# Splitting the operands of a VectorE scan between SBUF and PSUM, and giving GpSimd a quarter of the sum over states

## The chip, the core and the metric

The kernel runs on one core of a Trainium2 chip. The metric is the device time of one execution in microseconds, the median of several runs. Profiles are of one execution on that core.

## The reference

A block with two branches on the same normalised input of shape (2, 2048, 256): a selective scan (256 channels, 16 states per channel) and a mixture of 8 experts with 2 chosen per token. Cut to the scan, which is all that the change touches:

```
delta = softplus(x @ W_delta.T + delta_bias)
B_sel, C_sel = x @ W_B.T, x @ W_C.T           # each (b, l, 256, 16)
for each step t:
    A_bar = exp(delta_t * A)
    h     = A_bar * h + (A_bar - 1) / A * B_t * x_t
    y_t   = sum over the 16 states of h * C_t
out = x + scan(xn) + moe(xn)
```

## The kernel before

The program has four parts: a prologue (layer norm, transposes, routing), the scan of batch row 0 with the splitting of the expert weights and the scattering of tokens beside it, the experts, and the scan of batch row 1 with the gathering and adding of the expert outputs beside it. Both scans are the function `scan_phase`, with `row` 0 or 1.

A scan goes over 4 chunks of 512 positions. In a chunk there are 32 tiles, `s` = 0 to 31: the channels are cut into two halves `hf` of 128 partitions, and `tile(s)` gives half s // 16 and state n = s % 16. A tile is 128 channels x 512 positions of one state. Three of the four chunks (in row 0 on GpSimd none) are one loop body with the chunk's number in a register; the last one is written out.

For each tile, in the kernel before:

- ScalarE makes a = exp(A delta) (`exp_tile`, L701) into a ring of four buffers, and copies the last column of h for the next chunk (`save_state`, L691).
- TensorE makes B and C of the tile, each as six matmuls of 512 columns into a PSUM bank, two banks for B and two for C (`project`, L934, called by `project_b` and `project_c`).
- VectorE makes u = (a - 1) B (`u_op`, L861), from one SBUF and one PSUM operand into SBUF.
- GpSimd makes u x (L783), from SBUF to SBUF.
- VectorE scans (`scan_op`, L869) with a and u x, both in SBUF; makes h rA C (`hc_op`, L878); and adds that to y in PSUM (`acc_op`, L889), for the last state into `yall` in SBUF.

The order on each engine is written out in its `body`; semaphores with absolute counts tie them together. VectorE's order is `u_op(s)`, `scan_op(s-1)`, `acc_op(s-2)`, `hc_op(s-1)`, so that an operation seldom follows the one it needs. TensorE's is B of s, C of s-1. B of s waits for the u of tile s-2 (the bank's former reader), C of s for the product of tile s-2. Exponentials run three tiles ahead.

Beside the tiles ScalarE does softplus for the next chunk after tile 6 (L89 to L96; TensorE's projection for it stands at s = 3, L76), scales and rounds weight pieces in row 0 (L717, L721) and weights expert outputs in row 1 (L736). GpSimd adds the halves of x (`restore_x`, L767), finishes delta (L793, L798), makes the low part of weight pieces in row 0 (L804), issues indirect DMAs (L810, L832) and adds expert outputs in row 1 (L819, L825). At the end y is turned by eight transposes on TensorE (`turn`, L951) and added to the output on VectorE (`close_op`, L897).

Of the kernel before, what the change touches and what calls it, by code (L numbers as in the profile page):

```python
# [513 lines left out]
def scan_phase(nc, io, keep, banks, ctx, row):  # L514
# [14 lines left out]
    aexp = sb("aexp", [P, AR, CH], F32)  # L529
    ub = sb("ub", [P, 2, CH], F32)  # L530
    uxb = sb("uxb", [P, 2, CH], F32)
    hb = sb("hb", [P, AR, CH], F32)
    hcb = sb("hcb", [P, 2, CH], F32)
    x32 = sb("x32", [P, KC, CH], F32)
    state = sb("state", [P, TILES], F32)
    Bps, Cps, Yps, Ops = banks[0:2], banks[2:4], banks[4:6], banks[6:8]
    xT, WB, WC, A = keep["xT"], keep["WB"], keep["WC"], keep["A"]
# [4 lines left out]
    C_ready = sem("C_ready")  # L542
    u_done = sem("u_done")
    ux_done = sem("ux_done")
    h_done = sem("h_done")
    hc_done = sem("hc_done")
    acc_done = sem("acc_done")
    state_saved = sem("state_saved")
    x32_done = [sem("x32_done0"), sem("x32_done1")]
# [5 lines left out]

    U_CR, UX_CR, H_CR, HC_CR, ACC_CR, ST_CR, D_CR = 2, 1, AR, 2, 1, AR, 1
    AHEAD = AR - 1
    ACCS = TILES - KC
    Z_AT, Z_LOG, D_NEXT, D_HERE = 3, 6, 20, 2
# [122 lines left out]
    def _(act):  # L682
# [6 lines left out]
        def save_state(c, s):  # L689
            act.wait_ge(h_done, c * TILES + (s + 1 + H_CR))  # L690
            nc.scalar.activation(state[:, s:s + 1], hb[:, s % AR, CH - 1:CH], ACT.Copy).then_inc(state_saved, 1)  # L691

        def exp_tile(c, s):

            hf, n = tile(s % TILES)
            if n == 0:
# [43 lines left out]
        def take_y(c, g, last):  # L740

            act.wait_ge(acc_done, (c + (1 if last and g == 0 else 0)) * ACCS + 1)
            act.wait_ge(turned, group_at(c, g, last) + 1)
            nc.scalar.activation(ycur[:, g], yall[:, bass.ds(group_chunk(c, g, last), 1)].squeeze(1), ACT.Copy,
                                 scale=1.0 / (WSCALE * WSCALE)).then_inc(ycur_done, 1)

        for s in range(AHEAD):
            exp_tile(0, s)
        chunks(act, body)

    @block.gpsimd
    def _(pool):
        pool.sem_inc(ux_done, UX_CR)
        pool.sem_inc(delta_done, D_CR)
# [9 lines left out]
        def restore_x(c, hf, products):  # L764

            pool.wait_ge(ux_done, products + 1)
            nc.gpsimd.tensor_tensor(x32[:, hf], chunk(xT, c)[:, 0, hf], chunk(xT, c)[:, 1, hf],  # L767
                                    ALU.add).then_inc(x32_done[hf], 1)

        def body(c, last, final, scatter=()):  # L770
# [76 lines left out]
    def _(dve):  # L847
        v = nc.vector
        dve.sem_inc(u_done, U_CR)  # L849
        dve.sem_inc(h_done, H_CR)  # L850
        dve.sem_inc(hc_done, HC_CR)
        dve.sem_inc(acc_done, ACC_CR)
# [439 lines left out]
```

## Time and profile before

| | us |
|---|---|
| median of 3 runs | 1458.59 (1458.08 to 1458.7) |
| span of the profiled execution | 1459.1 |
| VectorE busy | 1122.0 (77%) |
| TensorE busy | 1220.7 (84%) |
| GpSimd busy | 870.4 (60%) |
| ScalarE busy | 593.4 (41%) |
| mean granted TensorE clock | 0.951 of full speed |

Busy time is the union of an engine's instructions in the one execution profiled. The shares are averages over the four parts, which have different limits: the scans lie at about 98 to 562 us and 998 us to the end, the experts between them.

### The profile page before, as it was taken

How to read it: one execution, taken by the hardware profiler on the slowest of the kernel's cores; microseconds unless marked ns; L12 is line 12 of the kernel's file. 1: busy time of each engine (PE TensorE's matmuls, PEld its weight loads, DVE VectorE, ACT ScalarE, POOL GpSimd, SP SyncE). 2: the span in 40 equal slices, each digit the busy share in tenths (PEclk: the TensorE clock that was granted, in tenths of full speed). 3: DMA queues.
4: the chain of work that ended last, by engine and by line, in shares of the span. 5: the costliest groups of instructions: out<-in, count | busy, mean ns of one | idle time of the engine just before them, and what ended most of it. 6: DMA issues, size and time to landing. Idle time of an engine off the chain costs nothing. (4 is left out here: it accounts for less than half of the span.)

```text
span 1459.1 us, 23731 instructions
## 1 busy us (share of the span) xinstructions
PE 1220.7 (84%) x7674; PEld 727.2 (50%) x7674; DVE 1122.0 (77%) x1357; ACT 593.4 (41%) x1128; POOL 870.4 (60%) x582
## 2 busy tenths in 40 slices
PE   1668888878879776999999999999888878888775
PEld 0533333333333324899989999995333333333332
DVE  6869999999999995334334334336999999999998
ACT  3735425425434533444444444443532532532331
POOL 3639979979988983010010010015978978988975
PEclk9569999999999998999999999999999999999998
DMA  6672312321321325777777777762102101101100
GB/s 208 220 243 80 133 70 83 112 93 53 137 97 47 112 101 182 257 244 256 257 243 258 257 243 258 257 200 89 40 15 61 36 18 58 40 18 54 37 11 30
DMA packets 89546, 189.84 MB, mean 130 GB/s; under 512 B 13249, under 2 KB 63937, under 8 KB 79521
## 3 DMA queue, kind: packets, MB, share of 16 engines
q1 hardware_dynamic: 75872, 126.56, 26.2%
q0 software_dynamic: 13632, 62.80, 13.2%
q8 instruction: 18, 0.29, 0.1%
q14 instruction: 24, 0.19, 0.0%
HBM read 139.52 MB, written 49.81 MB: 130 GB/s over the span
## 5 line engine op out<-in xcount | busy, mean ns | idle before, releaser
L783 POOL TENSOR_TENSOR uxb<-ub,x 128x512 f32<-128x512 f32 x256 | 466.9, 1825 | 100.3 <-DVE ub L861 97.1
L934 PE MATMUL bank<-k_xT,k_WC 128*128 (+1 forms) x1536 | 388.2, 390 | 150.8 <-DVE hcb L878 130.3
L869 DVE TENSOR_TENSOR_SCAN hb<-aexp,state,uxb 128x512 f32<-128x512 f32 x256 | 417.0, 1629 | 25.4 <-POOL uxb L783 25.4
L934 PE MATMUL bank<-k_xT,k_WB 128*128 (+1 forms) x1536 | 388.2, 391 | 10.3 <-DVEq L849 10.0
L934 PEld LDWEIGHTS bank<-k_xT,k_WC 128*128 128x128 f16 x1536 | 139.1, 99 | 382.8 <-DVE hcb L878 207.0
L691 ACT ACTIVATE state<-hb 128x1 f32<-128x1 f32 x256 | 51.7, 202 | 553.7 <-DVE hb L869 553.7
L934 PEld LDWEIGHTS bank<-k_xT,k_WB 128*128 128x128 f16 x1536 | 153.9, 101 | 203.7 <-issue 21.4
L1062 POOL DMA_DIRECT2D w<-wsplit x39 | 20.9, 537 | 381.0 <-DVE yo L1192 372.5
L1102 PE MATMUL bank<-xbt,k_xT 128*128 128x256 f16 x1872 | 213.0, 274 | 2.7 <-ACT xbt L1148 2.7
L1117 PE MATMUL bank<-w,hs 128*128 128x256 f16 x1872 | 210.6, 273 | 0.0
L1102 PEld LDWEIGHTS bank<-xbt,k_xT 128*128 128x128 f16 x1872 | 184.2, 98 | 25.4 <-issue 1.8
L1117 PEld LDWEIGHTS bank<-w,hs 128*128 128x128 f16 x1872 | 181.6, 98 | 20.4
L861 DVE SCALAR_TENSOR_TENSOR ub<-aexp,bank 128x512 f32<-128x512 f32 x256 | 173.0, 676 | 13.8 <-PE bank L934 12.1
L1159 ACT ACTIVATE h<-bank,k_yall 128x256 f32<-128x256 f32 x312 | 127.1, 475 | 135.6 <-PE bank L1102 130.0
L701 ACT ACTIVATE aexp<-k_dcur,k_A 128x512 f32<-128x512 f32 x256 | 180.6, 708 | 3.4 <-DVEq L850 2.4
L878 DVE SCALAR_TENSOR_TENSOR hcb<-hb,k_rA,bank 128x512 f32<-128x512 f32 x240 | 176.1, 734 | 0.9
L1183 DVE CAST hs<-h 128x1024 f16<-128x1024 f32 x78 | 54.0, 692 | 143.9 <-ACT h L1159 143.9
L889 DVE TENSOR_TENSOR bank<-bank,hcb 128x512 f32<-128x512 f32 x224 | 149.9, 669 | 0.0
L1192 DVE SCALAR_TENSOR_TENSOR yo<-bank,b 128x512 f32<-128x512 f32 x39 | 27.0, 691 | 114.0 <-PE bank L1117 114.0
L832 POOL DMA_INDIRECT k_xT<-ys,sidx x64 | 92.4, 1444 | 9.8 <-issue 6.0
L1185 DVE TENSOR_TENSOR hs<-h,hs 128x1024 f16<-128x1024 f32 x78 | 95.6, 1225 | 2.7
L810 POOL DMA_INDIRECT xs<-xrows,k_slot x64 | 83.5, 1305 | 10.1 <-issue 9.6
(121 smaller groups left out, 759.3 us busy)
## 6 DMA issues: line engine op xcount, KB each, us to landing
k_xT<-wsplit SPq DMA_DIRECT2D x39, 1024.0 KB, 4.9
w<-wsplit POOLq DMA_DIRECT2D x39, 1024.0 KB, 5.4
k_yall<-in_W SPq DMA_DIRECT2D x32, 512.0 KB, 4.3
wsplit<-k_yall SPq DMA_DIRECT2D x32, 512.0 KB, 3.2
xs<-k_yall SPq DMA_DIRECT2D x1, 9984.0 KB, 32.1
k_yall<-xs SPq DMA_DIRECT2D x39, 256.0 KB, 4.8
ys<-yo SPq DMA_DIRECT2D x39, 256.0 KB, 2.2
b<-in_b POOLq DMA_DIRECT2D x39, 128.0 KB, 5.4
```

Of the source, the lines that this page charges most:

```text
L701: nc.scalar.activation(aexp[:, s % AR], dcur[:, hf, :], ACT.Exp, scale=A[:, hf, n:n + 1]).then_inc(a_ready, 1)
L783: nc.gpsimd.tensor_tensor(uxb[:, s % 2], ub[:, s % 2], x32[:, hf], ALU.mult).then_inc(ux_done, 1)
L832: nc.gpsimd.indirect_dma_start(out=gat[:, g, q, k, :], out_offset=None, in_=io["ys"], in_offset=bass.IndirectOffsetOnAxis(sidx[:, g, k, q: ...
L861: v.scalar_tensor_tensor(ub[:, s % 2], aexp[:, s % AR], -1.0, Bps[s % 2][:], ALU.add, ALU.mult).then_inc(u_done, 1)
L869: v.tensor_tensor_scan(hb[:, s % AR], aexp[:, s % AR], uxb[:, s % 2], state[:, s:s + 1], ALU.mult, ALU.add).then_inc(h_done, 1)
L878: v.scalar_tensor_tensor(dst, hb[:, s % AR], keep["rA"][:, hf, n:n + 1], Cps[s % 2][:], ALU.mult, ALU.mult).then_inc(hc_done, 1)
L889: v.tensor_tensor(dst, Yps[hf][:], hcb[:, s % 2], ALU.add).then_inc(acc_done, 1)
L934: ins = mm(bank[:], W[:, a, kc, n, hf * P:(hf + 1) * P], chunk(xT, c)[:, b, kc, :], start=(k == 1), stop=(k == 3 * KC))
L1102: ins = mm(Hps[fc // 2][:, fc % 2 * BT:(fc % 2 + 1) * BT], w1[:, par, kc, a, fc * P:(fc + 1) * P], xbt[:, par, c, kc, :], start=(k == 1), ...
L1117: ins = mm(Yps[par][:, s * D:(s + 1) * D], hs[:, par, a, fc, s * P:(s + 1) * P], w2[:, par, fc // (FC // 2), c, fc % (FC // 2), :], start= ...
L1159: nc.scalar.activation(h32[:, fc, :], Hps[fc // 2][:, fc % 2 * BT:(fc % 2 + 1) * BT], ACT.Gelu_apprx_tanh, bias=b1[:, par, fc:fc + 1], sca ...
L1185: v.tensor_tensor(hs[:, par, 1, fs, :], h32[:, fs, :], hs[:, par, 0, fs, :], ALU.subtract).then_inc(hlo_done, 1)
```

## The change

The product (a - 1) x B is computed in another order and other places. ScalarE makes a - 1 (`less_one`, an activation Copy with bias -1) two tiles ahead, GpSimd multiplies it by x, and VectorE multiplies that by B in place, in B's PSUM bank. The scan then reads a from SBUF and the other operand from PSUM. The product with C is written in place into C's bank, and y is summed in SBUF (`yall`), where the add reads y from SBUF and the product from PSUM.

Every fourth state (n = 3, 7, 11, 15) goes another way: its product with C is written to SBUF (`ypool` for n = 3, `hcb` for the others), and GpSimd adds them up in `ypool` (`add_share`) and at the end adds `ypool` to y. The ring of h has two buffers instead of four. VectorE's order is now ux, scan, product with C, add, all of the same tile. B of tile s waits for the scan of s-2, C of s for the sum (or product) of s-2.

```diff
@@ scalar
+        def less_one(c, s):
+            act.wait_ge(a_ready, c * TILES + (s + 1))
+            act.wait_ge(ax_done, c * TILES + s)
+            nc.scalar.activation(em1[:, s % 2], aexp[:, s % AR], ACT.Copy, bias=-1.0).then_inc(em1_done, 1)
         def body(c, last, final):
             for s in range(TILES):
                 if not (final and s + AHEAD >= TILES):
                     exp_tile(c, s + AHEAD)
+                if not (final and s + EM_AHEAD >= TILES):
+                    less_one(c, s + EM_AHEAD)
                 save_state(c, s)
@@ gpsimd
+        def add_share(c, s):
+            hf, n = tile(s)
+            if n == PQ - 1:
+                return
+            before = c * (KC * PADDS) + (hf * PADDS + n // PQ - 1)
+            pool.wait_ge(acc_done, c * TILES + (s + 1 + ACC_CR))
+            if n // PQ > 1:
+                pool.wait_ge(pacc_done, before + PA_CR)
+            nc.gpsimd.tensor_tensor(ypool[:], ypool[:], hcb[:, (hf * PADDS + n // PQ) % 2],
+                                    ALU.add).then_inc(pacc_done, 1)
+            if n == N - 1:
+                pool.wait_ge(pacc_done, before + 1 + PA_CR)
+                dst = chunk(yall, c)[:, hf]
+                nc.gpsimd.tensor_tensor(dst, dst, ypool[:], ALU.add).then_inc(y_done, 1)
             for s in range(TILES):
-                nc.gpsimd.tensor_tensor(uxb[:, s % 2], ub[:, s % 2], x32[:, hf], ALU.mult).then_inc(ux_done, 1)
+                nc.gpsimd.tensor_tensor(ax[:, s % 2], em1[:, s % 2], x32[:, hf], ALU.mult).then_inc(ax_done, 1)
+                if s >= 2 and on_pool(tile(s - 2)[1]):
+                    add_share(c, s - 2)
...
+            add_share(c, TILES - 1)
@@ vector
-            v.scalar_tensor_tensor(ub[:, s % 2], aexp[:, s % AR], -1.0, Bps[s % 2][:], ALU.add,
-                                   ALU.mult).then_inc(u_done, 1)
+            v.tensor_tensor(Bps[s % 2][:], ax[:, s % 2], Bps[s % 2][:], ALU.mult).then_inc(ux_done, 1)
-            v.tensor_tensor_scan(hb[:, s % AR], aexp[:, s % AR], uxb[:, s % 2], state[:, s:s + 1],
+            v.tensor_tensor_scan(hb[:, s % HR], aexp[:, s % AR], Bps[s % 2][:], state[:, s:s + 1],
-            dst = Yps[hf][:] if n == 0 else hcb[:, s % 2]
+            if n == 0:
+                dve.wait_ge(y_done, c * KC + (hf + 1))
+                dst, done = chunk(yall, c)[:, hf], acc_done
+            elif n == PQ - 1:
+                dst, done = ypool[:], acc_done
+            elif on_pool(n):
+                dve.wait_ge(pacc_done, c * (KC * PADDS) + (hf * PADDS + n // PQ))
+                dst, done = hcb[:, (hf * PADDS + n // PQ) % 2], acc_done
+            else:
+                dst, done = Cps[s % 2][:], hc_done
-            dst = chunk(yall, c)[:, hf] if n == N - 1 else Yps[hf][:]
-            v.tensor_tensor(dst, Yps[hf][:], hcb[:, s % 2], ALU.add).then_inc(acc_done, 1)
+            dst = chunk(yall, c)[:, hf]
+            v.tensor_tensor(dst, dst, Cps[s % 2][:], ALU.add).then_inc(acc_done, 1)
             for s in range(1, TILES + 1):
-                if not (final and s == TILES):
-                    u_op(c, s)
+                ux_op(c, s - 1)
                 scan_op(c, s - 1)
-                if s >= 2:
-                    acc_op(c, s - 2)
                 hc_op(c, s - 1)
+                acc_op(c, s - 1)
@@ tensor
-            pe.wait_ge(hc_done, c * TILES + (s + 1))
+            pe.wait_ge(acc_done, c * TILES + (s + 1))
             project(Cps[s % 2], WC, c, s, C_ready)
-            pe.wait_ge(u_done, c * TILES + (s + 1))
+            pe.wait_ge(h_done, c * TILES + (s - 1 + H_CR))
             project(Bps[s % 2], WB, c + s // TILES, s % TILES, B_ready)
```

## Rows read from the trace of the kernel before

**Rows 1.** Table by stretches, first scan; busy us (instructions) of each engine.
```profile
98.00:562.00 464.00, 375.16 (x1584) 151.14 (x1583) 440.08 (x505) 196.41 (x352) 407.22 (x240) 0.96 0.27 94
```
**Rows 2.** Groups of instructions, whole span: the scan.
```profile
L869 DVE TENSOR_TENSOR_SCAN hb<-aexp,state,uxb 128x512 f32<-128x512 f32 x256 | 417.0, 1629 | 25.4 <-POOL uxb L783 25.4
```
**Rows 3.** Timeline (start us, us, what) of a quiet tile.
```profile
204.14 1.27 DVE L869 TENSOR_TENSOR_SCAN hb<-aexp,state,uxb 128x512 f32<-128x512 f32 x1
...
205.33 0.67 DVE L889 TENSOR_TENSOR bank<-bank,hcb 128x512 f32<-128x512 f32 x1
...
205.91 0.73 DVE L878 SCALAR_TENSOR_TENSOR hcb<-hb,k_rA,bank 128x512 f32<-128x512 f32 x1
206.57 0.67 DVE L861 SCALAR_TENSOR_TENSOR ub<-aexp,bank 128x512 f32<-128x512 f32 x1
...
206.70 1.47 PE L934 MATMUL bank<-k_xT,k_WC 128*128 x6
207.16 1.27 DVE L869 TENSOR_TENSOR_SCAN hb<-aexp,state,uxb 128x512 f32<-128x512 f32 x1
```
**Rows 4.** Timeline of a scan beside three GpSimd operations.
```profile
301.24 5.45 DVE L869 TENSOR_TENSOR_SCAN hb<-aexp,state,uxb 128x512 f32<-128x512 f32 x1 [0.34 <-POOL uxb L783]
...
302.26 2.13 POOL L804 TENSOR_TENSOR k_yall<-k_yall 128x1024 f16<-128x1024 f32 x1
304.33 1.26 POOL L783 TENSOR_TENSOR uxb<-ub,x 128x512 f32<-128x512 f32 x1
```
**Rows 5.** Timeline of VectorE: scans of tile 0, chunks 0 and 3 of each row.
```profile
103.90 1.28 DVE L869 TENSOR_TENSOR_SCAN hb<-aexp,state,uxb 128x512 f32<-128x512 f32 x1
...
449.39 1.27 DVE L869 TENSOR_TENSOR_SCAN hb<-aexp,state,uxb 128x512 f32<-128x512 f32 x1
...
1002.58 1.28 DVE L869 TENSOR_TENSOR_SCAN hb<-aexp,state,uxb 128x512 f32<-128x512 f32 x1 [0.70 <-POOL uxb L783]
...
1339.44 1.28 DVE L869 TENSOR_TENSOR_SCAN hb<-aexp,state,uxb 128x512 f32<-128x512 f32 x1
```
**Rows 6.** Timeline of VectorE: the last adds of chunks, and one product.
```profile
218.99 0.69 DVE L889 TENSOR_TENSOR k_yall<-bank,hcb 128x512 f32 x1 [0.23 <-DVE hcb L878]
...
561.03 0.69 DVE L889 TENSOR_TENSOR k_yall<-bank,hcb 128x512 f32<-128x512 f32 x1
...
1449.75 0.73 DVE L878 SCALAR_TENSOR_TENSOR hcb<-hb,k_rA,bank 128x512 f32<-128x512 f32 x1
1450.51 0.69 DVE L889 TENSOR_TENSOR k_yall<-bank,hcb 128x512 f32<-128x512 f32 x1
```
**Rows 7.** The view of line L889: its register operations (ns min/median/max).
```profile
L889 DVEq FUSED_REGOPS  x12: 57/60/89, 161.7 to 1338.1; - x12
```
**Rows 8.** Timeline: an add of 256 elements from SBUF in the prologue.
```profile
91.38 0.42 DVE L441 TENSOR_TENSOR cs<-cs,off 128x256 f32<-128x256 f32 x1
```
**Rows 9.** Timeline: delta's projection, and transposes and closing adds at the end.
```profile
223.65 2.75 PE L76 MATMUL bank<-k_xT,k_Wd 128*128 x12
...
1452.34 1.97 PE L951 MATMUL bank<-k_ident,ycur 128*128 128x128 f32 x8 [4.62 <-ACT ycur L744]
1454.42 1.28 DVE L897 TENSOR_TENSOR ob<-ob,bank 128x512 f32<-128x512 f32 x2 [3.22 <-PE bank L951]
```
**Rows 10.** Timeline: scan of tile 6, exponential of tile 10 after softplus.
```profile
125.38 1.28 DVE L869 TENSOR_TENSOR_SCAN hb<-aexp,state,uxb 128x512 f32<-128x512 f32 x1 [1.35 <-POOL uxb L783]
...
133.91 0.72 ACT L701 ACTIVATE aexp<-k_dcur,k_A 128x512 f32<-128x512 f32 x1
```
**Rows 11.** Timeline: an indirect DMA issued by GpSimd.
```profile
140.90 1.01 POOL L810 DMA_INDIRECT xs<-xrows,k_slot  x1 [0.15 <-issue]
```
**Rows 12.** Timeline: six matmuls after two idle times of TensorE.
```profile
137.94 2.74 PE L934 MATMUL bank<-k_xT,k_WC 128*128 x6 [3.76 <-DVE hcb L878]
...
1055.55 1.47 PE L934 MATMUL bank<-k_xT,k_WC 128*128 x6 [1.70 <-DVE hcb L878]
```
**Rows 13.** Chain that ended last, in order of time.
```profile
1062.26 5.76 PE bank L934 x18
```

More of the change, by code:

```diff
@@ L529, in scan_phase @@
     aexp = sb("aexp", [P, AR, CH], F32)
-    ub = sb("ub", [P, 2, CH], F32)
-    uxb = sb("uxb", [P, 2, CH], F32)
-    hb = sb("hb", [P, AR, CH], F32)
+    em1 = sb("em1", [P, 2, CH], F32)
+    ax = sb("ax", [P, 2, CH], F32)
+    HR = 2
+    hb = sb("hb", [P, HR, CH], F32)
     hcb = sb("hcb", [P, 2, CH], F32)
+    ypool = sb("ypool", [P, CH], F32)
     x32 = sb("x32", [P, KC, CH], F32)
     state = sb("state", [P, TILES], F32)
-    Bps, Cps, Yps, Ops = banks[0:2], banks[2:4], banks[4:6], banks[6:8]
+    Bps, Cps, Ops = banks[0:2], banks[2:4], banks[6:8]
     xT, WB, WC, A = keep["xT"], keep["WB"], keep["WC"], keep["A"]
@@ L542, in scan_phase @@
     C_ready = sem("C_ready")
-    u_done = sem("u_done")
+    em1_done = sem("em1_done")
+    ax_done = sem("ax_done")
     ux_done = sem("ux_done")
@@ L547, in scan_phase @@
     acc_done = sem("acc_done")
+    pacc_done = sem("pacc_done")
+    y_done = sem("y_done")
     state_saved = sem("state_saved")
@@ L554, in scan_phase @@
     delta_done = sem("delta_done")
-    U_CR, UX_CR, H_CR, HC_CR, ACC_CR, ST_CR, D_CR = 2, 1, AR, 2, 1, AR, 1
+    AX_CR, UX_CR, H_CR, HC_CR, ACC_CR, ST_CR, D_CR = 1, 2, AR, 0, 2, HR, 1
     AHEAD = AR - 1
-    ACCS = TILES - KC
+    EM_AHEAD = AHEAD - 1
+    PQ = 4
+    PADDS = N // PQ - 1
+    DHC = N - N // PQ - 1
+    PA_CR = 2
     Z_AT, Z_LOG, D_NEXT, D_HERE = 3, 6, 20, 2
@@ L593, in tile, with on_pool @@
         return s // N, s % N
+    def on_pool(n):
+        return n % PQ == PQ - 1
     def chunk(t, c):
@@ L690, in save_state @@
             act.wait_ge(h_done, c * TILES + (s + 1 + H_CR))
-            nc.scalar.activation(state[:, s:s + 1], hb[:, s % AR, CH - 1:CH], ACT.Copy).then_inc(state_saved, 1)
+            nc.scalar.activation(state[:, s:s + 1], hb[:, s % HR, CH - 1:CH], ACT.Copy).then_inc(state_saved, 1)
         def exp_tile(c, s):
@@ L740, in take_y @@
         def take_y(c, g, last):
-            act.wait_ge(acc_done, (c + (1 if last and g == 0 else 0)) * ACCS + 1)
+            act.wait_ge(y_done, (c + (1 if last and g == 0 else 0)) * KC + 1)
             act.wait_ge(turned, group_at(c, g, last) + 1)
@@ L748, in _ @@
             exp_tile(0, s)
+        for s in range(EM_AHEAD):
+            less_one(0, s)
         chunks(act, body)
@@ L752, in _ @@
     def _(pool):
-        pool.sem_inc(ux_done, UX_CR)
+        pool.sem_inc(ax_done, AX_CR)
+        pool.sem_inc(pacc_done, PA_CR)
+        pool.sem_inc(y_done, 1)
         pool.sem_inc(delta_done, D_CR)
@@ L764, in restore_x @@
         def restore_x(c, hf, products):
-            pool.wait_ge(ux_done, products + 1)
+            pool.wait_ge(ax_done, products + AX_CR)
             nc.gpsimd.tensor_tensor(x32[:, hf], chunk(xT, c)[:, 0, hf], chunk(xT, c)[:, 1, hf],
                                     ALU.add).then_inc(x32_done[hf], 1)
+        def add_share(c, s):
[12 more added lines that the diff above has]
+                nc.gpsimd.tensor_tensor(dst, dst, ypool[:], ALU.add).then_inc(y_done, 1)
         def body(c, last, final, scatter=()):
@@ L848, in _ @@
         v = nc.vector
-        dve.sem_inc(u_done, U_CR)
+        dve.sem_inc(ux_done, UX_CR)
         dve.sem_inc(h_done, H_CR)
-        dve.sem_inc(hc_done, HC_CR)
         dve.sem_inc(acc_done, ACC_CR)
@@ L876, in hc_op @@
             dve.wait_ge(h_done, c * TILES + (s + 1 + H_CR))
-            dst = Yps[hf][:] if n == 0 else hcb[:, s % 2]
-            v.scalar_tensor_tensor(dst, hb[:, s % AR], keep["rA"][:, hf, n:n + 1], Cps[s % 2][:], ALU.mult,
-                                   ALU.mult).then_inc(hc_done, 1)
+            if n == 0:
[8 more added lines that the diff above has]
+                dst, done = Cps[s % 2][:], hc_done
+            v.scalar_tensor_tensor(dst, hb[:, s % HR], keep["rA"][:, hf, n:n + 1], Cps[s % 2][:], ALU.mult,
+                                   ALU.mult).then_inc(done, 1)
         def acc_op(c, s):
             hf, n = tile(s)
-            if n == 0:
+            if n == 0 or on_pool(n):
                 return
-            dve.wait_ge(hc_done, c * TILES + (s + 1 + HC_CR))
-            dve.wait_ge(acc_done, c * ACCS + (hf * (N - 1) + n - 1 + ACC_CR))
-            dst = chunk(yall, c)[:, hf] if n == N - 1 else Yps[hf][:]
-            v.tensor_tensor(dst, Yps[hf][:], hcb[:, s % 2], ALU.add).then_inc(acc_done, 1)
+            dve.wait_ge(hc_done, c * (KC * DHC) + (hf * DHC + n - n // PQ))
+            dve.wait_ge(acc_done, c * TILES + (s + ACC_CR))
+            dst = chunk(yall, c)[:, hf]
+            v.tensor_tensor(dst, dst, Cps[s % 2][:], ALU.add).then_inc(acc_done, 1)
         def close_op(c, g, half, last):
```

10 lines of the change are left out of this document (4 added, 6 removed).

## The prediction

> **What bounds the kernel now.** The scan phases come first in the order of reading: the kernel has three parts (scan of batch row 0 from about 98 us, experts from about 562 us, scan of row 1 from about 998 us), and the diff touches only the scans. In the table by stretches VectorE is busy 440 of the 464 us of the first scan, GpSimd 407, TensorE 375, ScalarE 196 [rows 1]. So VectorE bounds it. Then the groups of instructions: the 256 scans cost 417 us, 1629 ns each on average [rows 2], while an undisturbed one takes 1.27 us [rows 3]. 256 x (1.63 - 1.27) = 92 us of VectorE's time is not its own work.
>
> The timeline shows where it comes from. In a quiet stretch a tile (one state n of one half) is scan, add, product with C, first product, and the next scan starts 3.02 us after the last [rows 3]. Where GpSimd runs several operations without a pause, a scan of 5.45 us stands: it ends at 306.69, 1.1 us after the last of them (305.59), about its own 1.27 us, so it waited until GpSimd let go [rows 4]. The other VectorE operations (one SBUF and one PSUM operand each) keep 0.67 and 0.73 us whatever GpSimd does. Only the scan has both large operands in SBUF.
>
> What the chunks cost with this: scan of tile 0 to scan of tile 0 gives 345.5 us for the first three chunks of row 0 (103.90 to 449.39), 112.3 us for the fourth up to the end of its last add (561.72), 336.9 us for three chunks of row 1 (1002.58 to 1339.44), and 111.8 us for the last (to 1451.20) [rows 5, 6].
>
> **The change part by part. VectorE's tile.** Before, neighbouring instructions were independent and overlapped by 0.07 to 0.09 us (add to product 0.58 us start to start, product to next 0.66) [rows 3]. Now first product, scan, product with C and add of one tile each wait for the one just before. Such a hand-over is seen at 0.03 us (1449.75 + 0.73 to 1450.51) where addresses are fixed and at 0.23 us where the address of y depends on the loop's counter (218.99) [rows 6]. But the register operation behind the latter stands once per half and looped chunk (12 in all) [rows 7], and the new adds use the same address for a whole half, so I take 0.03 and keep 0.23 as a bound. A tile with an add: 0.70 + (1.28 + 0.03) + (0.75 + 0.03) + 0.58 = 3.37 to 3.38 us. A tile without (n = 0, and n = 3, 7, 11, 15, whose share goes to GpSimd; 10 of 32): 0.70 + 1.31 + 0.66 = 2.67 us. A chunk: 22 x 3.38 + 10 x 2.67 = 101.1 us. The old one at 3.02 us would be about 96: the change pays 5 us per chunk for the chain of dependent steps and saves the 92 us / 8 = 11.5 us of blocked scans, plus waits for `uxb`.
>
> A scan with one operand in PSUM is not in this trace. The nearest rows: an SBUF-only add of 256 elements takes 0.42 us and the PSUM add of 512 takes 0.67, which is 0.98 ns per added element and leaves no extra for PSUM [rows 3, 8]. I take 1.28 us. The two kinds of VectorE operation with a PSUM operand differ by 0.06 us among themselves (0.67 and 0.73); I allow 0.07 either way, 1.21 to 1.35 us, 18 us over 256 scans.
>
> The Trainium skill ("VectorE: DVE Perf Modes", section on the TRN2 errata) speaks against the change here: it gives a fixed part of 120 cycles for a PSUM source against 58 for SBUF. By it each scan would be some 0.065 us dearer (an estimate from that page). The row of the PSUM add above doesn't bear it out.
>
> **The matrix products.** B of tile s now waits for scan s-2 instead of the first product s-2, and C of s-1 follows it. Six matmuls last 1.47 us and twelve 2.75, so six more cost 1.28 us [rows 3, 9]. C of s-1 is ready 0.06 + 1.28 + 1.47 + 0.11 = 2.92 us after scan s-2 (hand-overs from 206.64 to 206.70 and from 1454.31 to 1454.42) [rows 3, 9]. VectorE wants it 2.70 us after, if tile s-2 had no add: 0.22 us lost, eight times a chunk, 1.8 us. The delta projection at s = 3 (12 more matmuls) makes C of tile 3 ready after 8.04 us against 6.77 wanted: 1.3 us in each of 7 chunks. The eight transposes (1.97 us) at s = 22 in row 1: 0.65 us.
>
> **ScalarE.** It gets 256 copies with bias, 0.7 us each by the exponential's 0.72 [rows 10]; 1.6 us per tile in all is hidden under 3.3. It isn't hidden behind softplus. From the end of scan 6 (126.66) to the end of exponential 10 (134.63) are 7.97 us [rows 10]; then come a-1 of tile 9 (0.6 to 0.7), GpSimd's product (1.26) and hand-overs: the first product of tile 9 can start 9.9 us after scan 6. VectorE, with only two tiles in hand (a-1 has two buffers, h has two), is there after 3.37 + 2.67 + 0.2 + 1.39 = 7.6. Loss 2.3 us, 7 times. Before, the fourth h buffer and the missing a-1 covered this.
>
> **GpSimd.** Its product at 1.26 us, the indirect DMA at 1.01 and the split at 2.13 [rows 4, 11] give, with the eight adds, about 9.6 us per three tiles in row 0 against 9.9 for VectorE: just hidden. Two places aren't. In each chunk y of half 0 must be closed before tile 16's product: two adds after the last product, 0.06 + 1.26 + 0.06 + 1.26 + 0.03 = 2.7 us, against 2.1 natural: 0.6 us. At the end of a chunk GpSimd stands in order before the wait for the product of tile 31, does two adds, and only then the product of the next chunk's tile 0: 2.64 + 1.26 + 0.1 = 4.0 us in which VectorE has nothing (4.5 in row 1, where two small index copies come between; an estimate). Queued behind that wait are all GpSimd products of the next chunk, and VectorE and TensorE wait for them.
>
> **The clock.** In that hole TensorE idles some 4 us. After 3.76 us idle six matmuls took 2.74 instead of 1.47 (the level of 1.2 GHz instead of 2.4), after 1.70 us 1.47 [rows 12], and after another long hole 18 matmuls took 5.76 us [rows 13] against 1.47 + 2 x 1.28 = 4.0. Before, such stretches lay beside the queue of tiles in hand; now they are on the path: 1.7 us per chunk border. After softplus TensorE idles about 3 us in row 0 (2 in row 1, where the transposes fill it). Between the rows of 1.70 and 3.76 it is nearer to the second, so I charge 1.0 us, 4 times; the other end is nothing.
>
> **Sum.** Row 0, per chunk 101.1 + 1.8 + 0.6 + 1.3 + 2.3 + 4.0 + 1.7 = 112.8; three are 338.4 (-7.1), and 4.0 for the clock. The fourth: 102.9 + 0.6 + 1.3 + 2.3 - 0.6 + 2.6 for GpSimd's last adds = 109.1 (-3.2). Row 1: 102.9 + 0.6 + 1.3 + 2.3 + 0.65 + 2.4 (four closing adds, 0.6 each by [rows 9]) + 4.5 + 1.7 = 116.4; three are 349.1 (+12.2). The last, without softplus, projection and border: 107.4 (-4.4). Row 1 starts later by two more exponentials and the a-1: +1.6; row 0's start is held by the cold matmuls either way. The experts don't change. Net +3.1 us: span 1459.1 to 1462.2. The median of the runs is 0.5 us under the span, so 1462 us (1461.7).
>
> **Rivals.** *The clock holds.* If TensorE's clock stays up through holes of 3 to 4 us, 6 x 1.7 + 4.0 = 14 us go: 1448 us, faster. It decides at the chunk borders, where the sum is closest. For it: the hole is followed by matmuls that stand singly between waits, and part of the slow ones may hide under the first scan. Against: the 3.76 us row.
>
> *The address costs every add.* If the 0.20 us extra hand-over stands at each of the 22 adds in the six looped chunks: 132 x 0.20 = +26 us, 1488 us. For it the six idles of 0.23; against it the count of 12 register operations [rows 7].
>
> *PSUM operands cost the scan.* If each scan has a longer fixed part because one operand comes from PSUM, by the upper end of my bound, that is 0.07 x 256 = +18 us on VectorE's path: 1480 us. For it: no scan of this trace reads PSUM; against it the two adds [rows 3, 8]. This is the way of the errata section named above.
>
> *The blocking stays.* The scan might still exclude GpSimd, if the rule isn't both operands in SBUF. Then the 92 us return into a chain with no slack: about 1550 us. Against: first product and product with C run beside GpSimd at full speed in every tile.
>
> The Trainium skill ("SBUF — State Buffer", section "Who interferes with whom") says that a VectorE instruction with at most one SBUF input doesn't contend with GpSimd. The trace agrees (0.67 and 0.73 us beside running GpSimd products).
>
> **How the numbers follow.** My case 0.43, the clock holds 0.26, address 0.12, PSUM 0.12, blocking stays 0.03, and 0.04 for GpSimd becoming the bound in row 1's first half. Within 0.2% (2.9 us, about what a measurement of this kernel can tell) lies only the lower part of my case: 0.14. Faster has the clock case and a bit of mine: 0.35. Slower the rest: 0.51. My case alone reaches 1454 to 1470. The range takes in the clock case and most of the address and PSUM cases: 1443 to 1488. Since cases of both signs hold most of the chance, the own range stands beside it.
>
> **What would show it.** Scans at 1.26 to 1.30 us everywhere, GpSimd products at 1.26. VectorE's busy time down by some 110 us (92 and 64 adds less 0.67 x 64 = 43, plus the longer product) while the time stays. VectorE idle 4 us at each border before the first product of tile 0, released by GpSimd, and 2.3 us at tile 9. Tiles 3.38 and 2.67 us apart. Wrong if tiles with an add are 3.6 apart (address), scans 1.35 (PSUM), or if the border hole is under 2 us.

## The result

The changed kernel took 1482.16 us (median of 4 runs, 1480.61 to 1482.54) beside 1458.43 us for the kernel before on the same chip: a ratio of 1.0157 [1.0142, 1.0171]. It is slower by 23.7 us; the forecast was 3.5 us slower (1462, range 1443 to 1488). The sign is right, the size is not: the growth is nearly seven times the one forecast.

The page of the kernel after has this span and these busy times.

```profile
span 1480.3 us, 24423 instructions
...
PE 1224.7 (83%) x7674; PEld 721.6 (49%) x7674; DVE 1055.2 (71%) x1293; ACT 726.6 (49%) x1384; POOL 753.1 (51%) x646
...
L912 DVE TENSOR_TENSOR_SCAN hb<-aexp,state,bank 128x512 f32<-128x512 f32 x256 | 327.7, 1280 | 9.0
...
L905 DVE TENSOR_TENSOR bank<-ax,bank 128x512 f32<-128x512 f32 x256 | 176.6, 690 | 51.2 <-POOL ax L825 45.8
...
L932 DVE SCALAR_TENSOR_TENSOR bank<-hb,k_rA,bank 128x512 f32<-128x512 f32 x176 | 132.9, 755 | 32.0 <-PE bank L984 23.5
L943 DVE TENSOR_TENSOR k_yall<-k_yall,bank 128x512 f32 (+1 forms) x176 | 120.8, 687 | 6.1
```

The change does what it says. The scan's mean fell from 1629 ns [rows 2] to 1280, so the 92 us of blocking are gone, and VectorE's busy time fell from 1122.0 to 1055.2 us. In the table by stretches (window, length, then PE, PEld, DVE, ACT and POOL busy) VectorE is now busy 399 us of a window of 464 us in which [rows 1] show 440. Row 0 is still not shorter. What VectorE gained on its own work it now spends waiting, in part between its own dependent steps.

```profile
98.00:562.00 464.00, 376.35 (x1584) 149.90 (x1584) 399.49 (x473) 262.57 (x480) 351.28 (x272) 0.96 0.28 94
```

VectorE's timeline of a quiet tile, against [rows 3], in a looped chunk and then in a chunk that is written out behind the loop:

```profile
190.02 1.28 DVE L912 TENSOR_TENSOR_SCAN hb<-aexp,state,bank 128x512 f32<-128x512 f32 x1
191.33 0.75 DVE L932 SCALAR_TENSOR_TENSOR bank<-hb,k_rA,bank 128x512 f32<-128x512 f32 x1
192.12 0.69 DVE L943 TENSOR_TENSOR k_yall<-k_yall,bank 128x512 f32 x1
192.72 0.69 DVE L905 TENSOR_TENSOR bank<-ax,bank 128x512 f32<-128x512 f32 x1
193.45 1.28 DVE L912 TENSOR_TENSOR_SCAN hb<-aexp,state,bank 128x512 f32<-128x512 f32 x1
...
513.99 1.28 DVE L912 TENSOR_TENSOR_SCAN hb<-aexp,state,bank 128x512 f32<-128x512 f32 x1
515.38 0.76 DVE L932 SCALAR_TENSOR_TENSOR bank<-hb,k_rA,bank 128x512 f32<-128x512 f32 x1
516.17 0.69 DVE L943 TENSOR_TENSOR k_yall<-k_yall,bank 128x512 f32<-128x512 f32 x1
...
517.50 1.28 DVE L912 TENSOR_TENSOR_SCAN hb<-aexp,state,bank 128x512 f32<-128x512 f32 x1
```

A tile with an add takes 3.43 us in the loop and 3.51 written out, where 3.02 stood before. The scan, the product with C and the add each stand directly behind the instruction they depend on. Such a hand-over (from the end of one to the start of the next) takes 0.03 or 0.04 us in the loop, and from scan to product 0.11 us written out. Only the next tile's first product doesn't need the add before it and overlaps with it (192.12 + 0.69 = 192.81, start at 192.72).

The timeline at the first chunk border, with GpSimd, VectorE and TensorE:

```profile
211.51 0.75 DVE L932 SCALAR_TENSOR_TENSOR hcb<-hb,k_rA,bank 128x512 f32<-128x512 f32 x1
...
212.33 1.27 POOL L804 TENSOR_TENSOR ypool<-ypool,hcb 128x512 f32<-128x512 f32 x1 [7.73 <-DVE hcb L932]
...
213.68 1.26 POOL L810 TENSOR_TENSOR k_yall<-k_yall,ypool 128x512 f32<-128x512 f32 x1
214.90 1.26 POOL L825 TENSOR_TENSOR ax<-em,x 128x512 f32<-128x512 f32 x1
...
217.11 0.69 DVE L905 TENSOR_TENSOR bank<-ax,bank 128x512 f32<-128x512 f32 x1 [4.85 <-POOL ax L825]
...
219.18 2.56 PE L984 MATMUL bank<-k_xT,k_WB 128*128 x6 [4.89 <-DVE hb L912]
```

GpSimd's chain of two adds and a product is there as forecast, but it ends at 216.16 and VectorE starts only at 217.11. At the second border it is the same (GpSimd's product ends at 331.86), and there VectorE's timeline no longer names GpSimd but "issue", which means that VectorE waited for nothing that the profile shows:

```profile
332.87 0.70 DVE L905 TENSOR_TENSOR bank<-ax,bank 128x512 f32<-128x512 f32 x1 [4.92 <-issue]
```

By scans of tile 0 (102.7, 448.6, 1007.7 and 1361.8 us, against [rows 5]) the first three chunks of row 0 take 345.9 us (345.5 before) and three of row 1 354.1 (336.9).

### The profile page after: what moved, and what is told of

Read it like the earlier page. It is cut to its first block and busy times, and to the rows that moved or that the text cites. A ratio compares the mean times of both kernels' runs of the same rounds, so it can differ in the third digit from the quotient of the medians.

```text
span 1480.3 us, 24423 instructions
## 1 busy us (share of the span) xinstructions
PE 1224.7 (83%) x7674; PEld 721.6 (49%) x7674; DVE 1055.2 (71%) x1293; ACT 726.6 (49%) x1384; POOL 753.1 (51%) x646
## 5 line engine op out<-in xcount | busy, mean ns | idle before, releaser
L825 POOL TENSOR_TENSOR ax<-em,x 128x512 f32<-128x512 f32 x256 | 325.2, 1272 | 160.4 <-ACT em L720 82.8
L984 PEld LDWEIGHTS bank<-k_xT,k_WB 128*128 128x128 f16 x1536 | 135.5, 100 | 423.5 <-DVE hb L912 271.6
L912 DVE TENSOR_TENSOR_SCAN hb<-aexp,state,bank 128x512 f32<-128x512 f32 x256 | 327.7, 1280 | 9.0
L984 PEld LDWEIGHTS bank<-k_xT,k_WC 128*128 128x128 f16 x1536 | 154.0, 100 | 192.4 <-issue 18.8
L905 DVE TENSOR_TENSOR bank<-ax,bank 128x512 f32<-128x512 f32 x256 | 176.6, 690 | 51.2 <-POOL ax L825 45.8
L720 ACT ACTIVATE em<-aexp 128x512 f32<-128x512 f32 x256 | 157.1, 614 | 27.7 <-POOL ax L825 27.7
L932 DVE SCALAR_TENSOR_TENSOR bank<-hb,k_rA,bank 128x512 f32<-128x512 f32 x176 | 132.9, 755 | 32.0 <-PE bank L984 23.5
L943 DVE TENSOR_TENSOR k_yall<-k_yall,bank 128x512 f32 (+1 forms) x176 | 120.8, 687 | 6.1
L804 POOL TENSOR_TENSOR ypool<-ypool,hcb 128x512 f32<-128x512 f32 x48 | 60.9, 1268 | 74.4 <-DVE hcb L932 74.3
```

The costliest lines, as they stand in the source:

```text
L720: nc.scalar.activation(em1[:, s % 2], aexp[:, s % AR], ACT.Copy, bias=-1.0).then_inc(em1_done, 1)
L825: nc.gpsimd.tensor_tensor(ax[:, s % 2], em1[:, s % 2], x32[:, hf], ALU.mult).then_inc(ax_done, 1)
L905: v.tensor_tensor(Bps[s % 2][:], ax[:, s % 2], Bps[s % 2][:], ALU.mult).then_inc(ux_done, 1)
L912: v.tensor_tensor_scan(hb[:, s % HR], aexp[:, s % AR], Bps[s % 2][:], state[:, s:s + 1], ALU.mult, ALU.add).then_inc(h_done, 1)
L932: v.scalar_tensor_tensor(dst, hb[:, s % HR], keep["rA"][:, hf, n:n + 1], Cps[s % 2][:], ALU.mult, ALU.mult).then_inc(done, 1)
L943: v.tensor_tensor(dst, dst, Cps[s % 2][:], ALU.add).then_inc(acc_done, 1)
```

## The experiments

Each ratio is against runs of the kernel before that were made beside the experiment (their medians are 1459.74 to 1461.02 us, 1458.43 beside the change). A difference in us to the change is one of medians from different sittings and is good to some 2 to 3 us.

**e1_order: the add moved one scan later.** VectorE's add of a tile comes after the next tile's scan, as in the kernel before.

```
                 scan_op(c, s - 1)
+                if s >= 2:
+                    acc_op(c, s - 2)
                 hc_op(c, s - 1)
-                acc_op(c, s - 1)
```

> The changed kernel with one edit: VectorE adds tile s-1 into y after the scan of tile s instead of right after its own product (the old kernel's order of the add). Theory A (the chain of dependent steps sets the tile's time): three of the four hand-overs in a tile go, tiles with an add fall from 3.44 us to about 3.2 us, 22 x 8 x 0.25 = 44 us, so about 1438 us against 1482. Rival B (TensorE's products or GpSimd pace the tile at 3.44 us): the time stays within 10 us of 1482 and the gap moves to a wait for C or for GpSimd.

Measured: 1437.46 us, ratio 0.9853 [0.9836, 0.9869]. VectorE's timeline:

```profile
188.81 1.28 DVE L912 TENSOR_TENSOR_SCAN hb<-aexp,state,bank 128x512 f32<-128x512 f32 x1
190.00 0.66 DVE L943 TENSOR_TENSOR k_yall<-k_yall,bank 128x512 f32 x1
190.58 0.75 DVE L932 SCALAR_TENSOR_TENSOR bank<-hb,k_rA,bank 128x512 f32<-128x512 f32 x1
191.24 0.69 DVE L905 TENSOR_TENSOR bank<-ax,bank 128x512 f32<-128x512 f32 x1
191.96 1.28 DVE L912 TENSOR_TENSOR_SCAN hb<-aexp,state,bank 128x512 f32<-128x512 f32 x1
```

The add starts 0.09 us before the scan's end, and the product 0.08 before the add's. The tile falls from 3.43 to 3.15 us. The same instructions with the same operands are 45 us faster than in the change and, by the ratio, 21 faster than before: the order within the tile, and not the split of the operands, is what cost the change its gain.

**e2_border: the next chunk's first two products ahead of the last share.** The wait for the last add into y goes with it from state 0 to state 3, where ypool is written again, and row 1's gathers come two tiles later.

```
+            if not final:
+                product(c, TILES)
+                product(c, TILES + 1)
             add_share(c, TILES - 1)
```

> The changed kernel with GpSimd's products of the next chunk's tiles 0 and 1 put before the last share of the chunk, the wait for the closed y moved from the product of n = 0 to that of n = 3, and the gathers in row 1 two tiles later. Theory A (GpSimd's place in order makes the hole at each chunk border): all six borders lose their 4 to 4.9 us hole and the slow matmuls after it (1.7), and the eight waits at half a chunk (0.9) go: 6 x 6.2 + 8 x 0.9 = 44 us, about 1438 us. Rival C (in four of the six borders the loop's jump back is what VectorE waits for, since its first product starts 0.7 to 1.0 us after GpSimd's at two of them): the hole stays near 4.8 us at the four looped borders and only two go, so about 1462 us.

Measured: 1458.14 us, ratio 0.9991 [0.9981, 1.0]: 24 us better than the change, 20 worse than theory A and 4 better than rival C. Timelines of VectorE and then of GpSimd at row 0's first border:

```profile
209.91 0.75 DVE L940 SCALAR_TENSOR_TENSOR hcb<-hb,k_rA,bank 128x512 f32<-128x512 f32 x1
215.26 0.70 DVE L913 TENSOR_TENSOR bank<-ax,bank 128x512 f32<-128x512 f32 x1 [4.60 <-issue]
...
208.61 1.26 POOL L818 TENSOR_TENSOR ax<-em,x 128x512 f32<-128x512 f32 x1 [2.18 <-DVE bank L913]
210.74 1.27 POOL L804 TENSOR_TENSOR ypool<-ypool,hcb 128x512 f32<-128x512 f32 x1 [0.86 <-DVE hcb L940]
```

GpSimd's products for the next chunk were done by 209.87, and VectorE still stood for 4.60 us, now with nothing to wait for that the profile shows. At the border into the written-out chunk and at all of row 1's the hole is gone (scans of tiles 31 and 0 at 439.4 and 442.1, 1110.1 and 1112.9). So GpSimd's order was one cause of the border, and at the two jumps back of row 0 a second one of the same length lay beneath it. Rival C expected that at four borders; it is at two, since row 1's jumps show none. Row 1 got a new wait: scans of tiles 17 and 18 stand 5.3 us apart (1059.6, 1064.9), three times, where GpSimd has its two last adds of the half, the add of the block's input to the output (2.35 us) and a gather in one row ahead of the product.

**e3_bufs: four buffers for a-1 and for h in row 1.**

```
-    em1 = sb("em1", [P, 2, CH], F32)
+    ER = AR if combine else 2
+    em1 = sb("em1", [P, ER, CH], F32)
-    HR = 2
+    HR = AR if combine else 2
-    EM_AHEAD = AHEAD - 1
+    EM_AHEAD = AHEAD if combine else AHEAD - 1
```

> The changed kernel with four buffers for a-1 and for h, and a-1 made three tiles ahead, in row 1's scan only (row 0 has no room). Theory A (two buffers leave softplus uncovered): the 2 us wait of VectorE at tile 9 goes in the three chunks of row 1 and stays in row 0's four; 6 us less, about 1476 us. Rival: the wait turns into one for the exponential of tile 10, made after softplus, and nothing moves.

Measured: 1474.08 us, ratio 1.0102 [1.0085, 1.0119]: 8.1 us less than the change. The buffers carry VectorE over softplus, as expected: from the scan of tile 8 to that of tile 9 it is 3.65 us in row 1, where it was 5.65, and still 5.65 in row 0, which has no memory for them and wasn't tried. The slow matmuls behind softplus go too, which the expectation's 6 us left out: from tile 10 to 11 row 1's second and third chunk took 4.37 and 4.03 us in the change and take 3.44 here.

**e5_sbuf: the scan's second operand back in SBUF.** The product with B goes to an SBUF buffer `uxs`, and not in place into PSUM; the rest of the change stays. As there is one such buffer, the product also waits for the scan before it, which stands ahead of it on VectorE anyhow.

```
+            dve.wait_ge(h_done, c * TILES + (s + H_CR))
-            v.tensor_tensor(Bps[s % 2][:], ax[:, s % 2], Bps[s % 2][:], ALU.mult).then_inc(ux_done, 1)
+            v.tensor_tensor(uxs[:], ax[:, s % 2], Bps[s % 2][:], ALU.mult).then_inc(ux_done, 1)
```

> The changed kernel with the scan's second operand in SBUF again: VectorE's product of a-1, x and B goes to an SBUF buffer instead of B's PSUM bank; all else equal. If the scan blocks with GpSimd because both large operands are in SBUF: scans rise from 1.28 us to some 1.5 us or more on average, GpSimd operations that meet a scan from 1.27 to 2.2 us, and the time to 1500 to 1570 us. Rival (the blocking came from something else in the old kernel): scans stay at 1.28 us and the time at 1482 us.

Measured: 1634.77 us, more than either theory. It is a single run, but 153 us lie far outside what runs of one kernel differ by here (4.1 us at most). The scans' mean is 1853 ns, and GpSimd's products rise from 1272 to 1712 ns. Timeline of one beside three GpSimd operations:

```profile
203.38 1.17 POOL L792 TENSOR_TENSOR x<-k_xT 128x512 f32<-128x512 f16 x1
...
204.50 2.13 POOL L849 TENSOR_TENSOR k_yall<-k_yall 128x1024 f16<-128x1024 f32 x1
204.50 3.20 DVE L914 TENSOR_TENSOR_SCAN hb<-aexp,state,uxs 128x512 f32<-128x512 f32 x1
206.58 2.19 POOL L826 TENSOR_TENSOR ax<-em,x 128x512 f32<-128x512 f32 x1
```

The scan ends at 207.70, 1.07 us after the split beside it, as in [rows 4], and the GpSimd product behind it lasts 2.19 instead of 1.27. Putting one operand of the scan into PSUM is what takes the blocking away. In this order of work it is worth 153 us, and 256 x (1.853 - 1.280) = 147 us of it are the scans themselves: the chain has no slack to hide them in. The Trainium skill ("SBUF — State Buffer", section "Who interferes with whom") has it that a VectorE instruction with at most one SBUF input, outside the two-port modes, doesn't contend with GpSimd; the pair of this kernel and the change agrees, at 1853 and 1280 ns.

**e7_last: VectorE closes each row's last tile.**

```
             if not final:
                 add_share(c, TILES - 1)
...
+            if end:
+                v.tensor_tensor(dst, dst, ypool[:], ALU.add).then_inc(y_done, 1)
```

(`end` is the row's last tile; its product goes to the bank and is added by line L944.)

> The changed kernel, in which only the last tile of each row differs: VectorE, not GpSimd, adds the sixteenth state's share (0.69 from the bank) and GpSimd's sum of the earlier ones (0.42 of three SBUF operands) to y. GpSimd's last two adds (2.5 us) go. Theory A (the change of row to experts takes 6.2 us instead of 2.9 because GpSimd is the last engine to reach it): 1.5 us at the end of each row and 3.3 at the first, 6.3 us less: 1476 us. Theory B (those 3.3 us belong to the block's change itself, whichever engine comes last): 3.0 us less, 1479 us.

Measured: 1472.85 us, ratio 1.0086 [1.007, 1.0103]: 9.3 us less than the change, more than theory A's 6.3. TensorE's first work of the experts, in the kernel before, in the one after, and in this one (timelines; this one's with VectorE's last add of the row):

```profile
564.59 1.01 PE L1087 MATMUL bank<-k_ident,k_yall 128*128 128x128 f16 x8 [7.53 <-ACTq L1142]
```
```profile
568.33 1.01 PE L1137 MATMUL bank<-k_ident,k_yall 128*128 128x128 f16 x8 [12.61 <-ACTq L1192]
```
```profile
560.66 0.69 DVE L948 TENSOR_TENSOR k_yall<-k_yall,ypool 128x512 f32<-128x512 f32 x1
...
562.27 1.01 PE L1142 MATMUL bank<-k_ident,k_yall 128*128 128x128 f16 x8 [6.12 <-ACTq L1197]
```

From the end of y to the experts it is 2.87 us before (from 561.72), 6.20 after (from 562.13) and 0.92 here (from 561.35). Removing GpSimd's two late adds took this away. The last add, with both large operands in SBUF, took 0.69 us like an add with one in PSUM, and not the 0.42 of the expectation, which is [rows 8]'s time for 256 elements. Why the kernel before, where VectorE also came last, needed 2.87 stays open.

**e12_wait: the wait for y at state 3 instead of state 0.**

```
             if n == 0:
-                dve.wait_ge(y_done, c * KC + (hf + 1))
                 dst, done = chunk(yall, c)[:, hf], acc_done
             elif n == PQ - 1:
+                dve.wait_ge(y_done, c * KC + (hf + 1))
```

> The changed kernel, in which VectorE waits for GpSimd's last add into y not at state 0 of the next half but at state 3, where ypool is written again. Theory A (that wait cost 8.0 us in 8, about 1 us at each half border, and at the chunk border it is covered by the wait for GpSimd's product): 8 us less, 1474. Theory B (GpSimd is as late either way and the wait moves to state 1's product): 0 to 2 us less, 1481.

Measured: 1477.31 us, ratio 1.0119 [1.0104, 1.0135]. By the ratios this is 5.5 us less than the change, between the theories. The product of tile 16, in the kernel after and then in this one:

```profile
162.20 0.75 DVE L932 SCALAR_TENSOR_TENSOR k_yall<-hb,k_rA,bank 128x512 f32 x1 [0.93 <-POOL k_yall L810]
```
```profile
161.24 0.75 DVE L932 SCALAR_TENSOR_TENSOR k_yall<-hb,k_rA,bank 128x512 f32 x1 [0.27 <-PE bank L984]
```

What remains is the wait for C, 0.27 us, so 0.66 of the 0.93 is gained each time.

**e11_jump: VectorE's chunks written out in both rows, otherwise the change.**

```
-        chunks(dve, body)
+        for c in range(RCH):
+            body(c, combine and c == RCH - 1, c == RCH - 1)
```

> The changed kernel, in which VectorE's chunks are written out in both rows and nothing else differs. It measures what the jumps back cost the change itself. Theory A (VectorE starts 0.95 us late after the two jumps of row 0 and some 0.3 after those of row 1, and the rest of the border is GpSimd's): 2.5 us less, 1479.7. Theory B (written-out code is itself slower on VectorE: in the changed kernel's last chunks, which stand behind the loop, the tile takes 3.50 us and not 3.44): 0.06 x 22 more in six chunks less the 2.5, 5.5 us more, 1488.

Measured: 1482.01 us, ratio 1.0147 [1.0131, 1.0162], no difference from the change that can be told. Both effects are there and roughly cancel. VectorE's timeline at row 0's first border and a tile behind it:

```profile
215.04 0.69 DVE L905 TENSOR_TENSOR bank<-ax,bank 128x512 f32<-128x512 f32 x1 [3.94 <-POOL ax L825]
...
223.72 1.28 DVE L912 TENSOR_TENSOR_SCAN hb<-aexp,state,bank 128x512 f32<-128x512 f32 x1
225.10 0.76 DVE L932 SCALAR_TENSOR_TENSOR bank<-hb,k_rA,bank 128x512 f32<-128x512 f32 x1
...
227.22 1.28 DVE L912 TENSOR_TENSOR_SCAN hb<-aexp,state,bank 128x512 f32<-128x512 f32 x1
```

The idle of row 0's borders is 3.94 and 3.93 instead of 4.85 and 4.92 us. A quiet tile with an add is 3.50 instead of 3.43 long, but the tile behind one without an add has lost its wait for C (3.56 before), so that a group of four grew only from 13.21 to 13.27 us (scans at 185.21 and 198.48): 8 x 0.06 us in each of six chunks, 2.9 us.

**e4_all: the edits of e1, e2 and e3 together.**

> The three edits tried apart, together: each tile's add one scan later, the next chunk's two products ahead of the last share (with ypool's wait moved to where ypool is written), and in row 1 four buffers for a-1 and h. They saved 44.7, 24.0 and 8.1 us one by one against 1482.2. Theory A (they take away different waits, so they add up): 1405 us. Theory B (GpSimd in row 1 is now late, since its queue of products, shares and combine work has less time in a chunk of about 101 us; the waits that the border edit made in row 1's tiles 17 and 18, some 5 us a chunk, grow): 1420 to 1430 us. Both: VectorE's hole of 4.6 us at the two jumps back of row 0 stays.

Measured: 1413.61 us, ratio 0.9678 [0.9662, 0.9694]: between the theories, with the new waits of row 1 (scans at 1037.4, 1043.8, 1047.6, where 3.15 is a tile) and row 0's two holes.

**e6_written: the same, with VectorE's row 0 written out.**

> The kernel with all three edits, and in row 0 VectorE's four chunks are written out one behind the other (as GpSimd's already are), so that VectorE has no jump back in row 0; the other engines keep their loops. Theory A (the 4.6 to 4.9 us hole in VectorE at row 0's borders, which ends with nothing to wait for, is the engine's own instruction supply after its jump, and TensorE's slow clock behind it follows from it): the two holes of 4.6 go and with them 1.7 of slow clock each, 12 us less than the same kernel with the loop, 1393 if that is at 1405. Theory B (the hole comes with another engine's jump back, TensorE's or ScalarE's, whose results VectorE takes): the holes stay, 0 to -1 us.

Measured: 1409.55 us, ratio 0.9658 [0.9642, 0.9674]. It is 4 us less than e4_all, where theory A had 12. Both holes of row 0 are gone (scans 204.1, 207.2, 210.0), and its last chunk begins 13.7 us earlier (tile 0 at 416.4 against 430.1). But row 1 is 8.5 us longer. VectorE's timeline at row 1's first jump back:

```profile
1072.27 0.74 DVE L942 SCALAR_TENSOR_TENSOR hcb<-hb,k_rA,bank 128x512 f32<-128x512 f32 x1
1076.24 0.70 DVE L915 TENSOR_TENSOR bank<-ax,bank 128x512 f32<-128x512 f32 x1 [3.23 <-issue]
```

The hole appeared at row 1's jumps, where the same code had none in e4_all (1088.89 directly behind 1088.23). Row 1's code is the same; what changed is where it lies, behind a longer row 0, and the moment at which it runs.

**e9_both: VectorE written out in both rows.**

> The kernel with the three edits and with VectorE's chunks written out in both rows, not in row 0 alone. With row 0 alone written out, row 0 was 14 us shorter but the two jumps back in row 1 had got the hole that they had not had before (tile 0 to tile 1 of the chunk took 6.4 us, not 3.2, and the tiles behind it 1 to 2 us more), 8.5 us for the row. Theory A (the hole belongs to the jump, and where the code lies decides whether it shows): 8.5 us less, 1401. Theory B (row 1's loss has another cause, such as the combine work that now meets GpSimd at another moment): 1409, no change.

Measured: 1403.03 us, ratio 0.9605 [0.9592, 0.9619]. Theory A, within 2 us: the holes at row 1's jumps are gone too (scans 1076.0, 1079.2, 1082.0). (The tiles that the expectation calls 0 and 1 are 31 and the next chunk's 0.)

**e8_half: e6 with every second state's share added up by GpSimd** (`PQ = 2` instead of 4).

> The kernel with all edits and row 0 written out for VectorE, and every second state's share of y added up by GpSimd instead of every fourth's: VectorE loses 8 more adds a chunk of 0.67 us, GpSimd gains 8 of 1.27. Theory A (VectorE still sets the tile, GpSimd has 1.27 + 0.64 of work in a tile of 2.9): 8 x 8 x 0.67 = 43 us less than without it, 1350 if that is at 1393. Theory B (GpSimd's order now decides: its share of tile s stands between its products, 2.54 us in every second tile, beside weight pieces in row 0 and combine work in row 1, some 20 us a chunk): no gain in row 1, half in row 0, 1375 to 1395 us.

Measured: 1424.86 us, ratio 0.9756 [0.9739, 0.9772], 15 us slower than e6 and worse than both theories. The view of VectorE's waits (us in total, times, longest), for e6 and for this one:

```profile
DVE bank L915 <- POOL ax L820: 45.6, 25, 4.9
```
```profile
DVE bank L915 <- POOL ax L820: 72.1, 49, 4.9
DVE hcb L942 <- PE bank L999: 19.0, 16, 2.0
```

VectorE waits for GpSimd's product 49 times, not 25, and for C another 19 us. One of the new waits, in this kernel's timeline of GpSimd and VectorE:

```profile
182.09 1.27 POOL L806 TENSOR_TENSOR ypool<-ypool,hcb 128x512 f32<-128x512 f32 x1
...
183.33 1.15 POOL L793 TENSOR_TENSOR x<-k_xT 128x512 f32<-128x512 f16 x1
184.44 2.12 POOL L853 TENSOR_TENSOR k_yall<-k_yall 128x1024 f16<-128x1024 f32 x1
186.53 2.47 POOL L820 TENSOR_TENSOR ax<-em,x 128x512 f32<-128x512 f32 x2
187.81 0.70 DVE L915 TENSOR_TENSOR bank<-ax,bank 128x512 f32<-128x512 f32 x1 [2.10 <-POOL ax L820]
```

The share, x's restoring and the weights' split stand in one queue ahead of the product. In quiet tiles the gain is real (two tiles, one with its share on GpSimd, take 5.93 us: scans at 197.25 and 203.18), but each such queue gives it back: a chunk of row 0 takes 109.9 us (tile 0 at 212.3 and 322.2) where e6 has 104.6. Theory B had it the other way round: the loss is row 0's, and row 1's three looped chunks take 321.3 us against 326.0 in e6.

**e10_best: e9 with the rows' last tile closed by VectorE.**

> The same kernel, and VectorE closes each row's last tile itself, as tried alone, where it gave 9.3 us. Theory A (it is worth the same here, since GpSimd is as late at the end of the rows as in the changed kernel): 1392. Theory B (with the products ahead of the last share GpSimd ends nearer to VectorE, so that only its last two adds go, 2 x 1.5): 1398.

Measured: 1394.26 us, ratio 0.9543 [0.953, 0.9557]: 8.8 us less than e9, theory A. It beats the kernel before by 4.6% and the change by 6.0%. Its page:

```profile
span 1393.6 us, 24194 instructions
...
PE 1214.2 (87%) x7674; PEld 718.5 (52%) x7674; DVE 1023.0 (73%) x1297; ACT 738.6 (53%) x1384; POOL 749.0 (54%) x642
```

## Why the prediction was right in sign and short in size

The span grew by 21.2 us, 18.1 more than forecast. The time lies outside the 1454 to 1470 us that the forecast's own case reached. The range holds it only through the rivals, and it lies near the 1480 of *PSUM operands cost the scan*, whose mechanism the runs rule out: that is luck. So in part is the sign, since the own sum stood at +3.1 us and slower had a chance of 0.51.

**The rivals.** *Blocking stays* and *PSUM operands cost the scan* fell with the scan's 1280 ns (1.27 to 1.28 in [rows 3, 5]). The Trainium skill ("VectorE: DVE Perf Modes", section on the TRN2 errata), which has a longer fixed part for a PSUM source, isn't borne out by it. *The address costs every add* fell: no looped add in the rows above starts more than 0.04 us behind its product. *The clock holds* fell: at the border six matmuls took 2.56 us after 4.89 us idle, against 1.47 at full clock. Behind softplus it is mixed. In TensorE's timeline, in row 0 and in row 1:

```profile
252.99 2.25 PE L984 MATMUL bank<-k_xT,k_WB 128*128 x6 [2.88 <-DVE hb L912]
...
1043.95 1.47 PE L984 MATMUL bank<-k_xT,k_WB 128*128 x6 [2.88 <-DVE hb L912]
```

After nearly the same idle the six took 2.60, 2.25, 2.19 and (after 2.78) 1.67 us in row 0's four chunks, and 1.47, 2.23 and 1.56 in row 1's three. What VectorE then waited for TensorE's bank at tile 10 was 0.93 three times and 0.62 in row 0, where the forecast had 1.0 each, and nothing, 0.97 and 0.64 in row 1, where it had nothing. Behind the six borders the wait for that bank, at tile 1, was 1.72, 1.96, 2.54, 1.71, 2.55 and 1.62 us where the forecast had 1.7 each, and one of 2.55 stands at row 1's start.

**The tile: mechanism right, size off.** This is the main miss. The forecast composed 0.70 + 1.31 + 0.78 + 0.58 = 3.38 from rows of other pairs of instructions; the parts measured 0.73 + 1.31 + 0.79 + 0.60 = 3.43. A group of four tiles, with its one tile without an add (2.79, not 2.67) and the wait for C, took 13.21 us in the loop (scans at 186.46 and 199.67) where the sum had 13.03 (3 x 3.38 + 2.67 + 0.22), and 13.27 written out (520.27 and 533.54). Over eight groups that is 1.4 us in each of six chunks and 1.9 in each of two: 12.5 us. Part of the hundredths stood in the trace (adds of 0.69 us in [rows 6] beside the 0.67 of [rows 3]); what was not charged at all is the 0.11 from scan to product in a written-out chunk. The forecast took the 0.03 of product to add [rows 6], itself from a written-out chunk, for every pair; that pair kept it (515.38 + 0.76 = 516.14, add at 516.17), the other didn't. VectorE's busy time also fell by 67 us where the forecast had 110. By the groups' own times the scan, the two products and the add fell from 938.8 to 817.9 us, but busy time counts an overlap once: the overlaps of before are mostly gone with the new order, and the forecast left them out of this figure.

**The chunk border.** The chain of 4.0 us was right: from the end of VectorE's last product (211.51 + 0.75 = 212.26) to the end of GpSimd's (214.90 + 1.26 = 216.16) it is 3.90. What failed is the step that VectorE follows at once: 0.95 and 1.01 us more at two borders. e2, e4, e6 and e11 show why. VectorE has its own hole at row 0's jump back, which starts at the jump and covers some 4.6 to 4.9 us; GpSimd's chain hid most of it. With VectorE written out the border's idle is GpSimd's 3.94 us.

**The half border.** 0.6 us forecast, 8.0 us in 8 waits measured. 0.4 x 8 = 3 us; e12 returned 5.5 of it.

**Softplus.** 2.3 us forecast, 1.90 to 2.01 measured at tile 9; e3 confirms the cause. The projection's wait at tile 3, forecast at 1.3 us, came to 7.0 us in 7, 1.0 each.

**The end of row 0.** "The experts don't change" held (-0.4 us), but the way to them didn't: 3.3 us longer. The forecast charged GpSimd's last adds and not what comes after them; e7 shows that it hangs on these adds.

12.5 + 2 + 3 + 3.3 is 20.8 us against 18.1 to explain. Smaller terms stand on both sides: less for row 0's first scan (102.7 instead of 103.90, 1.2 us), the experts (0.4), softplus (0.3 x 7) and the projection (2.1); more for TensorE's bank behind the borders (1.9) and at row 1's start (2.55). With them it is 19.5 us: the account closes to some 2 us and not better.

**What weighed too little.** The forecast saw that the change pays for dependent steps (5 us a chunk), but took that as given. e1 shows it was the whole question: 45 us lie in one instruction's place.

## What to carry to other kernels

When a change removes contention, compose the new period from instruction pairs and look which neighbours now depend on each other: an independent instruction between two dependent ones is worth its overlap, here 0.28 us a tile and 45 us in all. Two operands in SBUF beside a busy GpSimd cost most where the chain has no slack (153 us here). At a loop's jump back look beneath the wait that the trace names: taking it away showed a second hole of nearly the same length.

## What the runs showed that was not expected

- After a jump back VectorE stood 3.1 to 4.9 us with nothing to wait for that the profile shows, in row 0's loop of the change (its second border), of e2 and of e4, and in row 1's of e6, but not in row 1's loop of e2 and e4, nor in the kernel before (at its first border VectorE's last add of the chunk starts at 218.99 and the next scan at 220.22). Written out, it never did. Whether the same loop has the hole changed with what stands ahead of it (row 1 in e4 and e6). That it is the engine's instruction supply is the likeliest reading; no run measured the supply itself. TensorE idles as long, and the slow matmuls behind it (2.74 us for six at 334.94 in the change, after 4.96 us idle) add to its price.
- Written-out code handed over from scan to product in 0.10 to 0.11 us and looped code in 0.03, with the same instructions (e11 against the kernel after). In e6 and e9, where an independent add stands between them, writing out cost such a tile nothing: it takes 3.15 us, as in e4's loop.
- Leaving a row for the experts took 0.92, 2.87 or 6.20 us after the last add of y, by which engine ended last and how late; only the change of 6.20 to 0.92 is shown by an experiment.
